# Moving the high and low parts of q and k, the weight modulation and the gate factors to other steps of an attention block

**Trace summary.** One profiled execution on the slowest core, in us unless ns is written; L12 is line 12 of the kernel. 1 busy time (PEld: TensorE's weight loads), 2 busy tenths in 40 slices (PEclk: granted clock), 3 DMA queues, 4 the chain that ended last, 5 costly groups with the idle time before them and its releaser, 6 DMA issues.

```text
span 225.0 us, 3450 instructions; the slowest of 8 cores (223.8 to 225.2 us)
## 1 busy us (share of the span) xinstructions
PE 213.5 (95%) x1222; PEld 112.6 (50%) x1222; DVE 157.3 (70%) x352; ACT 101.3 (45%) x143; POOL 162.2 (72%) x91
## 2 busy tenths in 40 slices
PE   7999998999999999999999799999999999999982
PEld 3485565555455454455445345553544435446441
DVE  0797874784986577457747975577767399269994
ACT  2475666545645463446335433552464336332210
POOL 4144726599589978787879769989979999991022
PEclk9999999999999999999999999999999999999997
DMA  4640000000001001000100010001000100000002
GB/s 115 166 97 1 3 0 0 3 1 1 0 17 34 0 1 38 12 0 3 47 1 0 0 40 12 0 15 36 1 0 25 27 0 3 0 0 1 0 0 93
DMA packets 6800, 4.46 MB, mean 20 GB/s; under 512 B 2760, under 2 KB 6272, under 8 KB 6784
## 3 DMA queue, kind: packets, MB, share of 16 engines
q1 hardware_dynamic: 6064, 4.12, 7.0%
q10 hardware_dynamic: 720, 0.14, 0.3%
HBM read 2.13 MB, written 0.52 MB: 12 GB/s over the span
## 4 chain that ended last, share of the span: by engine, by line
PE 78%; DVE 14%; DMA 2%; issue 2%; ACT 2%; POOL 1%; DVEq 0%; POOLq 0%; ACTq 0%
PE psum L1189 26%; PE psum L1170 17%; PE psum L1142 9%; PE psum L1179 6%; PE psum L1212 3%; DVE mx L817 3%; PE psum L1097 3%; DMA x_sb<-in_x 2%; PE psum L1104 2%; PE psum L1098 1%; PE psum L1201 1%; DVE q_lo L809 1%; PE psum L1283 1%; DVE wfb L788 1%; PE psum L1114 1%
## 5 line engine op out<-in xcount | busy, mean ns | idle before, releaser
L469 POOL TENSOR_TENSOR prob_sum<-prob_sum,probs 128x1024 f32<-128x1024 f32 x46 | 109.5, 2382 | 22.1 <-ACT probs L571 18.2
L817 DVE TENSOR_REDUCE mx<-psum 128x2 f32<-128x1024 f32 x64 | 77.8, 1221 | 36.3 <-PE psum L1142 36.1
L571 ACT ACTIVATE probs<-psum 128x1024 f32<-128x1024 f32 x64 | 62.3, 1024 | 69.7 <-PE psum L1179 68.6
L1189 PE MATMUL psum<-probs,v 128*64 128x512 f32 x256 | 62.2, 605 | 0.0
L1189 PEld LDWEIGHTS psum<-probs,v 128*64 128x64 f32 x256 | 15.4, 136 | 30.7 <-issue 24.9
L1142 PE MATMUL psum<-k_hi,q_hi 64*128 64x512 f32 x128 | 29.1, 452 | 1.5 <-DVE mx L817 1.2
L1170 PE MATMUL psum<-q_hi,k_hi 64*128 64x512 f32 x128 | 25.9, 400 | 0.0
L1170 PE MATMUL psum<-q_lo,k_hi 64*128 64x512 f32 x128 | 25.4, 391 | 0.0
L1179 PE MATMUL psum<-m_rows,minus 64*128 64x512 f32 x128 | 25.4, 388 | 0.0
L1170 PE MATMUL psum<-q_hi,k_lo 64*128 64x512 f32 x128 | 25.3, 389 | 0.0
L1142 PEld LDWEIGHTS psum<-k_hi,q_hi 64*128 64x128 f32 x128 | 12.0, 183 | 18.8 <-issue 12.6
(11 more groups left out here) (222 smaller groups left out, 247.6 us busy)
## 6 DMA issues: line engine op xcount, KB each, us to landing
rden<-den_inv SPq DMA_DIRECT2D x48, 32.0 KB, 1.9
x_sb<-in_x SPq DMA_DIRECT2D x2, 256.0 KB, 5.4
wmod_sb<-in_wmod SPq DMA_DIRECT2D x1, 256.0 KB, 3.9
w_stage<-in_w_v SPq DMA_DIRECT2D x1, 256.0 KB, 4.3
wo_sb<-in_w_out SPq DMA_DIRECT2D x1, 256.0 KB, 3.7
out<-x2b SPq DMA_DIRECT2D x2, 128.0 KB, 1.9
out<-w_stage SPq DMA_DIRECT2D x2, 128.0 KB, 1.9
m_rows<-mT SPq DMA_DIRECT2D x14, 2.0 KB
```

The source lines that it names most:

```text
L469: G.tensor_tensor(total, so_far, probs[(n * JT + t) % RING][:], ALU.add).then_inc(summed, 1)
L571: A.activation(probs[j % RING][:], scores(j).rearrange("p k n -> p (k n)"), ACT.Exp, scale=SCALE).then_inc(exp_done, 1)
L817: V.tensor_reduce(mx2[:, i % 2, :, i // 2], rows_banks(r), AX, ALU.max).then_inc(rows_max, 1)
L1189: mm = T.matmul(ps_o[head * DH:(head + 1) * DH, :], v[:, t, h * DH:(h + 1) * DH], probs[j % RING][:, head * BANK:(head + 1) * BANK], start ...
```

**Timings so far.**

- median of 3 runs: 227.37 us (227.0 to 228.85)
- the profiled execution's own time: 227.55 us
- its span, slowest core (core 5): 225.2 us
- busy: PE, DVE, ACT, POOL: 213.5, 157.3, 101.3, 162.2 us

**Task.**

```python
mod = (silu(c) @ wmod).reshape(8, 6, 1, -1)
sa, ca, ga, sb, cb, gb = (mod[:, i] for i in range(6))
ga = (2 * (ga >= 0) - 1) * maximum(abs(ga), 0.25)      # gb alike
h = layernorm(x) * (1 + ca) + sa
x = x + ga * attn(h)        # qk = h @ W_qk + b_qk; softmax(q k^T / 8) v; W_out; layernorm; (y + h) / sqrt(2)
h = layernorm(x) * (1 + cb) + sb
x = x + gb * ffn(h)         # h @ W_lin.T + b_lin + sum over the top 2 of 8 experts of weight * (h @ left) @ right
```

**Modification.** Three steps are moved; nothing is added or left out, and the work of PE, POOL and the DMA queues keeps its order.

1. For the seven groups of `BETWEEN`, ACT makes the high part between the two exponentials of the group (before: after both), and DVE makes the low part at the end of the same group (before: in the next group, behind its first maximum).
2. `gated_weights` is cut into three: the 128 multiplied columns stay in group 16, the copy of 40 columns goes to the end of group 18, and the product for `rightb` to the end of group 19.
3. All six stages of `gates` stand in group 0 (before: one in each of the groups 0, 1, 2, 4, 5 and 6).

```diff
@@ -612,14 +612,14 @@
+                    if j == 2 * g and g in BETWEEN:
+                        make_high(BETWEEN[g])
...
-                if g in BETWEEN:
-                    make_high(BETWEEN[g])
@@ -779,15 +779,18 @@
-            def gated_weights():
...
+            def gated_weights(stage):
+
+                if stage == 0:
+                    dve.wait_ge(bc_made, 2)
+                    dve.wait_ge(wf_landed, 16)
+                    own.did(V.tensor_tensor(wfb[:, 0:D], wf[:, 0:D], bc[:, 3, :], ALU.mult))
+                elif stage == 1:
+                    own.did(V.tensor_copy(wfb[:, D:FW], wf[:, D:FW]))
+                else:
+                    dve.wait_ge(right_landed, 16 * IT)
+                    own.settle()
+                    V.tensor_tensor(rightb[:], right_bd[:], over_tiles(bc[:, 3, :]), ALU.mult).then_inc(bc_used, 1)
@@ -1010,8 +1013,6 @@
-                if g - 1 in BETWEEN:
-                    make_low(BETWEEN[g - 1])
...
-                if n in (0, 1) and part < 3:
-                    gates(n * 3 + part)
-                if (n, part) == (4, 0):
-                    gated_weights()
+                if g in BETWEEN:
+                    make_low(BETWEEN[g])
+                if g == 0:
+                    for stage in range(6):
+                        gates(stage)
+                if n == 4 and part in (0, 2, 3):
+                    gated_weights((0, 2, 3).index(part))
```

**Predicted.** PE's work plus its stops was taken to bound the kernel. Removing 3.24 us of stops and adding 1.0 for `rightb` gave 2.24 us, from the median of 227.37 to 225.1 us; own range 224.6 to 225.7, wider range 223.8 to 226.8.

**After the run.** The edit saved 1.2% of the run time.

The changed kernel takes 224.43 us (median of 4 runs, 224.03 to 226.13). Against the runs of the kernel before the ratio is 0.9882 with a 95% interval of 0.9842 to 0.9922: faster by 1.2%, some 2.7 us. One run of the kernel before, at 254.74 us, was in a slower state and is not counted. Of these, 0.5 us lie ahead of group 1 and belong to the two executions, not to the change: before, the eight cores reach group 1's weighing between 40.1 and 42.0 us, after between 40.0 and 41.6. Another 0.3 us lie outside the spans (2.35 us before, 2.03 after). From there to the last group all eight cores show nearly the same difference, 2.6 to 2.85 us.

A forecast was written before the change was run, and what follows sets the result against it.

The forecast's parts named there:

- PE's stops are the time: Groups 10 to 22: a group lasts PE's work plus its stops; a removed stop is time won unless another replaces it.
- Low parts: Groups 10, 14, 18, 22: projections stop waiting for low parts, 1.75 us won; made at the preceding group's end, nothing waits.
- High parts: ACT, seven groups: high part gets no earlier, second exponential moves some 1.65 us later; costed at nothing.
- the cover of 1.4 us: Time to spare before PE's second set of scores in the next group would wait for the later exponentials.
- Gate factors: DVE, group 0: nineteen one-column instructions pass before 40.08, held at most by the sum ending at 38.15; cost nothing.
- The copy: End of group 18: 40 columns held 0.3 us by POOL's residual, group 19's maximum 0.2 late; cost nothing.
- `rightb`: End of group 19: product held by POOL's sum, about 2.3 us; group 20's maximum 1.25 late, PE loses 1.0 us.
- the known stops: Low-part waits in groups 10, 14, 18, 22 (1.75 us) and group 17's stop (1.49 us): 3.24 us removed.
- `rightb` not held: Rival for the product after group 19: not held or its stop hidden, giving 224.1 us; chance 0.15.
- the late copy: Rival: copy in group 18 misses the residual's end, waits 2.4 us more; 227.6 us in all; chance 0.12.
- smaller stop: Rival: a smaller new stop somewhere, such as a denominator waiting, costs 0.5 to 1.5 us; 225.6 to 226.6; chance 0.10.
- the exponential kept its cover: Opposes the rival that late second exponentials stop PE's scores in seven groups, 4.2 us, giving 229.3 us; chance 0.05.

The follow-up runs named there:

- the experiment with the residual: Changed kernel with POOL's residual of unit 4 behind its sum of step 6 instead of step 4; one run, 224.82 us.
- the run with the later exponentials: Changed kernel plus three 512-column copies on ScalarE between each of the seven high parts and the second exponential; 231.63 us, ratio 1.0178.

**Why the prediction was right, and where not.**

- **PE's stops are the time.** Right. The stretches of PE add up to 2.7 us, and so does the ratio (0.0118 × 227.4 = 2.7).
- **Low parts.** Price 1.75 given, 1.65 + 0.19 = 1.84 measured. The place was right (84.42, 0.5 us before the next maximum). The step said that nothing new waits for it. That holds only because the gate factors leave group 5 in the same change; alone, the low parts win nothing. The step had looked at group 9 only, so that it came out right is luck.
- **High parts.** Right: no gain, no cost; the cover of 1.4 us measured as 1.36.
- **Gate factors.** Costed at nothing: through with 0.28 us to spare. Missed were a gain of 0.22, because I looked for stops by idle time and this one shows none, and the coupling with the low part of group 5. Moving the gate factors is worth 2.05 us in this change (0.65 without against 2.7 with) and 0.2 by itself.
- **The copy.** Right to 0.05 us: asked 0.3 before the residual's end, no stop in group 19 (its maximum 0.04 late, where 0.2 was given). The margin is real: with it missed, the price was 2.9 us.
- **`rightb`.** The choice between a free and a held product was the open one. Held: 2.27 us, as given. The stop measured 0.83, given 1.0; the maximum was 1.03 late instead of 1.25. The Trainium skill, page "SBUF — State Buffer", section "Who interferes with whom", says that a VectorE instruction with two SBUF inputs contends with a GpSimd instruction that reads SBUF, and that the order of issue decides who blocks. The trace agrees: the product took 2.27 us where it asked while a sum ran, and 0.72 where it asked as one ended (the experiment with the residual). The prediction names the copy as its evidence for this rule, but the copy reads one tile only; the row of before that fits it is the one with two inputs, the 128 columns of L787.
- **Sum.** 2.24 given, 2.7 measured: 3.32 instead of 3.24 for the known stops, 0.83 instead of 1.0 for the new one, 0.22 not seen. The median of 224.43 lies just below the forecast's own range of 224.6 to 225.7 and inside the wider one.

The rivals: `rightb` not held was wrong, the late copy did not happen here, no smaller stop was added, and the exponential kept its cover.

**What to carry to other kernels.**

In this kernel a small two-input instruction on VectorE, or a copy of 40 columns, cost what was left of GpSimd's running instruction. In a kernel where the two engines work side by side in the same way, the place of such an instruction should be chosen by GpSimd's phase and by what stands behind it in VectorE's queue. Parts of such a change are not additive: here they give −0.05, +1.8 and −0.2 us alone and −2.7 together, since each moves the moment at which another one asks. Stops of a pipelined engine are found by comparing lengths of equal stretches, since a short one can leave no idle time in the trace, as the one of group 5 did.

**What the runs showed of the hardware that was not expected.**

The width of an instruction did not set its price beside GpSimd: one column took 1.96 and 2.18 us (L775), against 0.14 and 0.15 in the kernel before and the changed one, and 40 columns took 0.35, 1.66, 2.13 or 2.37 us, by the moment at which they asked; in the run with the later exponentials, where POOL's sum ends just as they ask, they took 0.16. Not every instruction is held: with the low parts alone the scaling of one column with one input tile (L774, 64.37) took 0.20 us while a sum ran, and the two-input product behind it 1.96. The hold works both ways: behind the product for `rightb`, which had asked first, GpSimd's residual took 1.75 instead of 1.27 us and a sum 2.84 instead of 2.4. On PE a stop costs about 0.25 to 0.3 us more than its idle time shows where a wait for a maximum or an exponential ends it (1.49 against 1.20 in group 17; 0.83 against 0.58 in group 20; 0.69 against 0.40 with the later exponentials). Where the projection waits for a low part it is 0.07 (0.56 against 0.49 in group 10).
